# Logits out of the values' and output projections, and the queries' low half split once

## The chip, the cores and the metric

One core of a Trainium2 chip runs the kernel as one launch. The metric is the device time in microseconds (us), median of 3 runs. TensorE (PE) multiplies matrices, VectorE (DVE) and ScalarE (ACT) work element by element on the on-chip memory (SBUF) and on the matmuls' banks (PSUM), GpSimd (POOL) works on the SBUF, SyncE (SP) issues loads and stores. Each has its own queue in order; semaphores tie them.

## The reference, cut

A block with a mixture of experts (MoE), decayed causal attention and the same MoE again, on 8192 rows of 256:

```python
x = x + 0.5 * ffn(layernorm(x), wg, w_gate, w_down)   # logits = tokens @ wg, top 2 of 8 experts
x = x + attn(layernorm(x), Wq, bq, Wk, bk, Wv, bv, Wo, bo, gamma)
x = x + 0.5 * ffn(layernorm(x), wg, w_gate, w_down)
# attn, 8 sequences of 1024, 16 heads of 16:
#   scores = (q @ k^T) * causal * gamma[h]**query_index;  out = (scores @ v) @ Wo.T + bo
```

The second `ffn` needs, for each row after the attention, the logits over 8 experts. The kernel computes them within the attention from rows that aren't normalised: `wgc` is `wg` less its column means, so the layer norm's mean falls out, and the factor 1/std is applied later.

## The kernel before

Matmuls whose inputs must be exact in 32 bits are made of three of type fp32r: each operand is split into a high part (a copy to fp32r) and a low part (the difference), and `three` (line 67) adds high x high, low x high and high x low. A "split" is therefore a copy, mostly by ScalarE, and a subtraction, `split_low` on VectorE or a like one on GpSimd.

Stages: constants; `route_first` (logits and statistics of the input); the first `moe`, which also loads and splits the attention's weights (`w_next`, lines 598 to 674) before its loop; `attention`; the second `moe`. In `moe` the matmuls `L70` to `L72` into `f_ps_up` and `f_ps_out` run back to back over 8 experts.

`attention` (line 812) handles blocks of 512 rows, two for each sequence of 1024, b = 0 to 15. A block is four slots, t = 0 to 3, of 128 rows. The engines loop over the 8 sequences with 8 slots written out, j = 1 to 8 (so t = 1, 2, 3, 0, 1, 2, 3, 0); VectorE, ScalarE and GpSimd jump back behind j = 8. TensorE's program is unrolled. The slot of TensorE (line 1337), in order: `scores` of slot q (L1273, needs ScalarE's copies of the last scores, the values' bias, and at t = 0 the whole block's `kl` and `qx`), `outputs_within` and `outputs_before` of slot q-1 (L1299, L1284), `running_state` (L1332, not in j = 8), `keys_by_token` (L1308), transposes (L1229) of result rows at t = 0 and 1 (`turn_rows3`) or of the normalised rows of block b+2 at t = 2 and 3 (`turn_rows`), logits by expert at t = 2 (L164) and their transpose at t = 3 (L1369), `values` of slot q+1 (into `a_ps_w` bank 0, which VectorE must have emptied), `queries` of block b+1 at t = 0 and 1, `keys` at t = 1 and 2 (banks 2 and 3), and `result` of slot q-1 (into `a_ps_r`).

The queries (L1114, `qt`) are laid out for the score matmuls in `qx`: two planes for even and odd heads, the other head's rows zeroed by `pair_mask`, each in a high and a low part. For half k of the block ScalarE writes two high planes (`high_queries`, L996), VectorE two low planes (`low_queries`, L1121: mask times query, less the high plane). The keys (L1003 bias, L1006 high part) get their low part from GpSimd (`low_keys`, L939), which also applies the causal mask to half of the scores (`masked_scores`, L946): in slots t = 2 and 3 first the two masks, then `low_keys` of k = 0 and 1 for the next block.

ScalarE's slot (line 1035): square root (t = 0), `high_queries` (t = 1, 2), two score copies (L1011), `keys_by_token`, `rows3` (t = 0, 1) or `turned` (t = 2, 3), `logits_out` (t = 3), `heads` (L1015, high part of the outputs), `by_expert` (t = 2), `keys` (t = 1, 2), `normalised` (L984; t = 0, 2). VectorE's slot (line 1168): scores (L1135), `low_queries` (t = 1, 2), running state, `turned` (t = 2, 3), `heads` (low part), values' bias (L1129), roots (t = 0), `queries` (t = 0, 1), `projected` (L1157: residual and statistics of slot q-1), statistics of block b+3 (t = 2), variances (t = 3).

Of the kernel before, what the change touches and what calls it, by code (L numbers as in the profile page):

```python
# [6 lines left out]
F32 = mybir.dt.float32  # L7
# [166 lines left out]
def route_first(nc, c, x, acc, w, w_gate, w_down):  # L174


    with ExitStack() as ctx:
# [98 lines left out]
        def _(dve):  # L276
# [6 lines left out]
            last.then_inc(centred, 1)  # L283
            for b in range(NB):
# [62 lines left out]
def moe(nc, c, w, w_gate, w_down, table, acc, tag, x=None, x_meta=None, w_next=()):  # L347
# [5 lines left out]
    with ExitStack() as ctx:  # L353
# [243 lines left out]
        next_in, next_hi = sem("next_in"), sem("next_hi")  # L597
        block = ctx.enter_context(nc.Block())
# [17 lines left out]
        def _(pool):  # L616
# [23 lines left out]
            for n, (raw, name) in enumerate(zip(next_raw, "qkvo")):  # L640
                pool.wait_ge(next_hi, n + 1)
                nc.gpsimd.tensor_tensor(c["w_lo"][name][:], raw[:], c["w_hi"][name][:].bitcast(F32), ALU.subtract)
# [23 lines left out]
        def _(act):  # L666
# [6 lines left out]
            for raw, name in zip(next_raw, "qkvo"):  # L673
                nc.scalar.copy(c["w_hi"][name][:], raw[:]).then_inc(next_hi, 1)
# [25 lines left out]
        def _(dve):  # L700
# [26 lines left out]
            ch.link(nc.vector.memset(expert[:], 0.0))  # L727
            norm(0, GATHERS)
            dve.wait_ge(xh_ready, 1)
            slot_gates(0)  # L730
            split_low(nc, xl[0][:], ps_in[:], xh[0][:]).then_inc(xl_ready, 1)
            per = 2 * JB + 1
# [27 lines left out]
        def _(pe):  # L760
# [23 lines left out]

            pe.wait_ge(normed, 1)
# [3 lines left out]
            up(0, 0)  # L789
            with pe.Fori(0, E) as e:  # L790
# [21 lines left out]
def attention(nc, c, acc, bq, bk, bv, bo, table, out):  # L812
    with ExitStack() as ctx:
# [9 lines left out]
        def several(n, name, shape, dt=F32):  # L823
# [9 lines left out]
        xb, xr, x2 = (several(2, n, [P, TPB, D]) for n in ("xb", "xr", "x2"))  # L833
        xn = sb("xn", [P, TPB, D])
        xth, xtl = several(2, "xth", [P, KD, BLK], F32R), several(2, "xtl", [P, KD, BLK], F32R)
        xt3, lt = sb("xt3", [P, KD, BLK]), sb("lt", [P, P])
        qt, kt = several(2, "qt", [P, KD, BLK]), several(2, "kt", [P, KD, BLK])

        qx = several(2, "qx", [P, 2, KD, 2, BLK], F32R)
# [26 lines left out]
        t3_done, xt3_ready, lt_done, lt_ready, lg_done, lg_ready = (sem(n) for n in ("t3_done", "xt3_s", "lt_done", "lt_s",  # L866
                                                                                     "lg_done", "lg_s"))
# [18 lines left out]
        def _(sp):  # L886
# [3 lines left out]
            def load_residual(b, s):  # L890
                sp.dma_start(xr[s][:], xv[b]).then_inc(xr_in[s], 16)
# [3 lines left out]
            def slot(r, j):  # L895
                q, b, s, t = place(r, j)
                if t == 0:

                    sp.wait_ge(x2_ready, q + 1)
                    sp.dma_start(ov[b - 1], x2[1 - s][:]).then_inc(x2_out[1 - s], 16)  # L900
                    sp.dma_start(tv[b - 1], x2[1 - s][:]).then_inc(x2_out[1 - s], 16)
# [7 lines left out]
            with nc.allow_non_contiguous_dma(reason="two columns of biases"):  # L909
                sp.dma_start(bq_c[:], bq.rearrange("(k p) -> p k", p=P)).then_inc(b_in, 16)  # L910
                sp.dma_start(bk_c[:], bk.rearrange("(k p) -> p k", p=P)).then_inc(b_in, 16)
            sp.dma_start(bv_r[:], bv.unsqueeze(0).to_broadcast([P, D])).then_inc(b_in, 16)
# [18 lines left out]
        def _(pool):  # L931
            def add_bias(s, n):
                pool.wait_ge(xr_in[s], 16 * n)
                nc.gpsimd.tensor_tensor(xr[s][:], xr[s][:], bo_r[:].unsqueeze(1).to_broadcast([P, TPB, D]),
# [22 lines left out]

# [519 lines left out]
```

## Time and profile before

| | |
|---|---|
| median of 3 runs | 2246.93 us (2246.24 to 2247.21) |
| the profiled execution | 2245.46 us, its span 2243.7 us |
| TensorE busy in the span | 2033.0 us (91%) |
| VectorE, ScalarE, GpSimd | 1449.3 (65%), 852.2 (38%), 1211.2 us (54%) |
| first `moe`, first rows to last | about 108 to 902 us |
| attention | 902 to 1403 us |
| second `moe` | 1403 to 2244 us |

TensorE's busy share counts matmuls that overlap; their start times in the timeline tell more. A line of the timeline merges neighbours of one kind (x8: eight of them). A bracket at its end is the time in which the engine stood idle before it, and who released it.

### The profile page before, as it was taken

To read this page: it belongs to the slowest core of one execution; us is meant where nothing else is said; L and a number is where in the kernel's file an instruction comes from. 1 tells how busy PE (TensorE), PEld (TensorE's weight loads), DVE (VectorE), ACT (ScalarE), POOL (GpSimd) and SP (SyncE) were. 2 spreads that over 40 slices of the span, in tenths; PEclk is the share of its full clock that TensorE was granted. 3 is DMA by queue.
4 is the path that set the end of the run, shared out by engine and by line. 5 is a ranking of instruction groups with operands and counts; after the bars stand their busy time and mean duration, and the time that the engine had idled before them with its cause. 6 is when DMAs were issued, how large, how long until landed. Compare 5 with 4: busy or idle time off the path is not lost. (4 is left out here: it accounts for less than half of the span.)

```text
span 2243.7 us, 46108 instructions
## 1 busy us (share of the span) xinstructions
PE 2033.0 (91%) x17713; PEld 1774.2 (79%) x17715; DVE 1449.3 (65%) x3107; ACT 852.2 (38%) x1685; POOL 1211.2 (54%) x1057
## 2 busy tenths in 40 slices
PE   5469999999999997599999998379999999999996
PEld 4259999998999986477777776268999989999896
DVE  6846665666656665587877877946565665656655
ACT  4423332333323333455555554423332333323332
POOL 5176666666666666355555555154444544445444
PEclk9779999999999999799999999789999999999998
DMA  7722342333423333222222222422332423324233
GB/s 257 140 71 47 82 82 47 81 47 82 83 47 81 47 81 47 62 77 77 77 77 77 77 77 77 41 77 48 79 81 47 85 47 80 80 47 85 47 80 43
DMA packets 142698, 166.47 MB, mean 74 GB/s; under 512 B 32625, under 2 KB 129137, under 8 KB 142449
## 3 DMA queue, kind: packets, MB, share of 16 engines
q0 software_dynamic: 54272, 70.08, 19.3%
q1 hardware_dynamic: 87360, 84.55, 13.4%
q10 hardware_dynamic: 976, 10.50, 1.4%
q8 instruction: 74, 1.21, 0.2%
q14 instruction: 16, 0.12, 0.0%
HBM read 114.36 MB, written 61.21 MB: 78 GB/s over the span
## 5 line engine op out<-in xcount | busy, mean ns | idle before, releaser
L669 ACT ACTIVATE f_gelu<-f_ps_up 128x512 f32<-128x512 f32 x514 | 307.1, 598 | 974.2 <-PE f_ps_up L72 974.2
L714 DVE CAST f_gh<-f_gelu 128x512 fp32r<-128x512 f32 x514 | 242.6, 472 | 570.0 <-ACT f_gelu L669 566.8
L70 PE MATMUL f_ps_out<-f_wdh,f_gh 128*128 128x256 f32 x2048 | 575.1, 281 | 4.5 <-DVE f_gl L65 4.4
L71 PE MATMUL f_ps_out<-f_wdh,f_gl 128*128 128x256 f32 x2048 | 572.4, 280 | 0.0
L72 PE MATMUL f_ps_out<-f_wdl,f_gh 128*128 128x256 f32 x2048 | 571.0, 279 | 0.0
L70 PE MATMUL f_ps_up<-f_xh,f_wgh 128*128 128x512 f32 x1028 | 413.1, 402 | 5.6 <-DVE f_xl L65 5.6
L70 PEld LDWEIGHTS f_ps_out<-f_wdh,f_gh 128*128 128x128 f32 x2048 | 385.8, 188 | 34.5 <-DVE f_gl L65 12.4
L72 PE MATMUL f_ps_up<-f_xl,f_wgh 128*128 128x512 f32 x1028 | 407.8, 397 | 0.0
L71 PE MATMUL f_ps_up<-f_xh,f_wgl 128*128 128x512 f32 x1028 | 407.8, 397 | 0.0
L71 PEld LDWEIGHTS f_ps_out<-f_wdh,f_gl 128*128 128x128 f32 x2048 | 385.0, 188 | 22.9
L72 PEld LDWEIGHTS f_ps_out<-f_wdl,f_gh 128*128 128x128 f32 x2048 | 385.4, 188 | 0.0
L65 DVE TENSOR_TENSOR f_gl<-f_gelu,f_gh 128x512 fp32r<-128x512 f32 x514 | 357.6, 696 | 17.7
L946 POOL TENSOR_TENSOR a_ss<-a_ss,causal 128x512 f32<-128x512 f32 x130 | 184.5, 1440 | 159.7 <-ACT a_ss L1011 159.6
L658 POOL DMA_INDIRECT after_moe<-f_rows,f_idx_acc x128 | 213.1, 1665 | 56.2 <-issue 29.2
L658 POOL DMA_INDIRECT out_rows<-f_rows,f_idx_acc x128 | 211.2, 1650 | 56.4 <-issue 29.2
L72 PEld LDWEIGHTS f_ps_up<-f_xl,f_wgh 128*128 128x128 f32 x1028 | 193.8, 189 | 46.7
L70 PEld LDWEIGHTS f_ps_up<-f_xh,f_wgh 128*128 128x128 f32 x1028 | 193.9, 189 | 30.3 <-DVE f_xl L65 6.4
L71 PEld LDWEIGHTS f_ps_up<-f_xh,f_wgl 128*128 128x128 f32 x1028 | 194.3, 189 | 23.1
L621 POOL DMA_INDIRECT f_xg<-dispatch_rows,f_idx_row x128 | 132.4, 1034 | 57.9 <-issue 29.9
L621 POOL DMA_INDIRECT f_xg<-in_x,f_idx_row x128 | 127.8, 999 | 56.9 <-issue 29.3
L621 POOL DMA_INDIRECT f_xg<-token_gates,f_idx_row x128 | 127.2, 994 | 40.2 <-issue 40.2
L654 POOL COPY f_idx_acc<-f_slot_acc 128x4 int32 x64 | 14.5, 227 | 231.1 <-DVE f_rows L709 231.0
(232 smaller groups left out, 3168.1 us busy)
## 6 DMA issues: line engine op xcount, KB each, us to landing
f_wg_raw<-in_w_gate SPq DMA_DIRECT2D x18, 1024.0 KB, 5.0
f_wd_raw<-in_w_down SPq DMA_DIRECT2D x18, 1024.0 KB, 8.3
a_xb<-after_moe SPq DMA_DIRECT2D x20, 512.0 KB, 3.9
a_xr<-after_moe SPq DMA_DIRECT2D x18, 512.0 KB, 6.4
r_x<-in_x SPq DMA_DIRECT2D x16, 512.0 KB, 8.9
out_rows<-a_x SPq DMA_DIRECT2D x16, 512.0 KB, 4.0
dispatch_rows<-a_x SPq DMA_DIRECT2D x16, 512.0 KB, 5.7
f_xg<-in_x,f_idx_row POOLq DMA_INDIRECT x128, 2.8
```

Source lines behind the costliest of these rows:

```text
L65: return nc.vector.tensor_tensor(out, full, high.bitcast(F32), ALU.subtract)
L70: nc.tensor.matmul(out, ah, bh, start=first, stop=False)
L71: nc.tensor.matmul(out, al, bh, start=False, stop=False)
L72: return nc.tensor.matmul(out, ah, bl, start=False, stop=final)
L621: nc.gpsimd.indirect_dma_start(xg[s][:, t, cols], None, source, bass.IndirectOffsetOnAxis(ap=idx, axis=0)).then_inc(gathered[s], 16)
L654: nc.gpsimd.tensor_copy(idx_acc[:], slot_acc[:, bass.ds(n * TPB, TPB)]).then_inc(idx_set, 1)
L658: nc.gpsimd.indirect_dma_start(acc, bass.IndirectOffsetOnAxis(ap=idx_acc[:, t:t + 1], axis=0), rows[s][:, t, :], None, compute_op=ALU.add) ...
L669: nc.scalar.activation(g[s][:], ps_up[s][:], ACT.Gelu).then_inc(g_ready, 1)
L714: nc.vector.tensor_copy(gh[s][:], g[s][:]).then_inc(gh_ready, 1)
L946: nc.gpsimd.tensor_tensor(heads, heads, c["causal"][:].unsqueeze(1).to_broadcast([P, 2 * KD, CH]), ALU.mult).then_inc(masked, 1)
```

## The change

Logits. The output projection's weights `wo` get 8 more columns, Wo^T times `wgc`, computed once before the first expert's loop (four transposes and four small matmuls, a copy, a split). The values' weights `wv` get `wgc` itself as 8 more columns, so the values' matmul of the normalised rows gives the logits of the attention's input; VectorE multiplies them by the standard deviation kept for the block (`keep`), adds the output bias's share (`lg_bias`) and stores them as columns 256 to 263 of the residual tile `xr`. The output projection's 8 columns are added by `projected` in the same operation as its 256. One copy per block takes the logits out of `x2`. The transposes of result rows, the matmuls by expert, their transpose and all of their copies in the attention go.

Queries. ScalarE copies each half of the queries once to a high part `q2[:, 0]`, VectorE subtracts once to `q2[:, 1]`, and ScalarE writes all masked planes, high and low, from `q2`. ScalarE's `heads` moves to right behind its scores, VectorE's `heads` and `low_queries` behind the running state. The first block keeps the old way.

```diff
@@ route_first, DVE @@
+            dve.wait_ge(centred, 1)
+            ch.link(nc.vector.tensor_copy(c["w_hi"]["v"][:, :, D:], wgc[:, :, 0:E]))
+            split_low(nc, c["w_lo"]["v"][:, :, D:], wgc[:, :, 0:E], c["w_hi"]["v"][:, :, D:])
@@ moe, first one: PE, ahead of turn_in(0) @@
+                pe.wait_ge(next_in, 16 * len(w_next))
...
+                last.then_inc(wo_turned, 1)
+                pe.wait_ge(wo_t_ready, 1)
...
+                last.then_inc(wo_rated, 1)
@@ attention, ACT @@
             def high_queries(b, s, k):
                 act.wait_ge(q_taken, 2 * b + k + 1)
+                nc.scalar.copy(q2[:, 0, k], qt[s][:, k, :]).then_inc(qh_ready, 1)
+
+            def padded(b, s, k, part):
+                act.wait_ge((qh_ready, ql_ready)[part], 2 * b + k + 1)
                 for odd in range(2):
-                    last = nc.scalar.activation(qx[s][:, 0, k, odd, :], qt[s][:, k, :], ACT.Copy,
+                    last = nc.scalar.activation(qx[s][:, part, k, odd, :], q2[:, part, k].bitcast(F32), ACT.Copy,
                                                 scale=c["pair_mask"][:, odd * HD:odd * HD + 1])
-                last.then_inc(qh_ready, 1)
+                last.then_inc(qx_ready, 1)
...
                 scores(q, j % 2)
+                if not first:
+                    heads(q - 1, (j - 1) % 2)
                 keys_by_token(q + 1, (j + 1) % NV)
-                if t < 2 and not first:
-                    rows3(b - 1, t)
                 if t >= 2:
                     turned(b + 2, s, t - 2)
-                if t == 3:
-                    logits_out(b - 1)
-                if not first:
-                    heads(q - 1, (j - 1) % 2)
-                if t == 2:
-                    by_expert(b - 1)
                 if t in (1, 2):
+                    padded(b + 1, 1 - s, t - 1, 0)
                     keys(b + 1, 1 - s, t - 1)
+                if t in (2, 3):
+                    padded(b + 1, 1 - s, t - 2, 1)
                 if t in (0, 2):
                     normalised(b + 2, s, t // 2)
@@ attention, DVE @@
             def low_queries(b, s, k):
                 dve.wait_ge(qh_ready, 2 * b + k + 1)
-                for odd in range(2):
-                    last = nc.vector.scalar_tensor_tensor(qx[s][:, 1, k, odd, :], qt[s][:, k, :],
-                                                          c["pair_mask"][:, odd * HD:odd * HD + 1],
-                                                          qx[s][:, 0, k, odd, :].bitcast(F32), ALU.mult, ALU.subtract)
-                last.then_inc(ql_ready, 1)
-
-            def values(q, v):
+                split_low(nc, q2[:, 1, k], qt[s][:, k, :], q2[:, 0, k]).then_inc(ql_ready, 1)
+
+            def values(q, v, s, t):
+
                 dve.wait_ge(v_done, q + 1)
+                nc.vector.scalar_tensor_tensor(xr[s][:, t, D:], ps_w[0][:, D:D + E], keep[s][:, t:t + 1], lg_bias[:],
+                                               ALU.mult, ALU.add)
...
-                nc.vector.tensor_tensor(x2[s][:, t, :], ps_r[:, 0:D], xr[s][:, t, :], ALU.add).then_inc(x2_ready, 1)
+                nc.vector.tensor_tensor(x2[s][:, t, :], ps_r[:, 0:D + E], xr[s][:, t, :], ALU.add).then_inc(x2_ready, 1)
...
                 if t == TPB - 1:
                     ch.link(last)
                     ch.link(nc.vector.tensor_copy(mv3[:, bass.ds(TPB * b, TPB), :], mv3b[:]))
+                    nc.vector.tensor_copy(c["logits"][:, b + 1, :].rearrange("p (t e) -> p t e", e=E), x2[s][:, :, D:])
...
                 scores(q, j % 2)
+                if t == 3:
+                    ch.link(nc.vector.tensor_copy(keep[s][:], sd2[:]))
+                if j <= NR - 1 and not first:
+                    running_state(r, j - 1)
+                if not first:
+                    heads(q - 1, (j - 1) % 2)
                 if t in (1, 2):
                     low_queries(b + 1, 1 - s, t - 1)
-                if j <= NR - 1 and not first:
-                    running_state(r, j - 1)
                 if t >= 2:
                     turned(b + 2, s, t - 2)
-                if not first:
-                    heads(q - 1, (j - 1) % 2)
-                values(q + 1, (j + 1) % NV)
+                values(q + 1, (j + 1) % NV, nxt, (j + 1) % TPB)
@@ attention, PE @@
                 if t == 0:
                     pe.wait_ge(kl_ready, 2 * b + 2)
-                    pe.wait_ge(ql_ready, 2 * b + 2)
+                    if first:
+                        pe.wait_ge(ql_ready, KD)
+                    else:
+                        pe.wait_ge(qx_ready, 2 * KD * b)
...
-                    last = three(nc, ps_w[0][:, 0:D], xth[s][:, k, pos], xtl[s][:, k, pos],
+                    last = three(nc, ps_w[0][:, 0:D + E], xth[s][:, k, pos], xtl[s][:, k, pos],
                                  w_hi["v"][:, k, :], w_lo["v"][:, k, :], k == 0, k == KD - 1)
...
-                    last = three(nc, ps_r[:, 0:D], oth[p][:, k, :], otl[p][:, k, :],
+                    last = three(nc, ps_r[:, 0:D + E], oth[p][:, k, :], otl[p][:, k, :],
                                  w_hi["o"][:, k, :], w_lo["o"][:, k, :], k == 0, k == KD - 1)
```

At the attention's start there are, besides, one more load (`bo_c`, the output bias by columns), two small matmuls that give `lg_bias` (PE waits for VectorE's copy of it ahead of its first `keys_by_token`), and two copies to `keep`.

## Rows read from the trace of the kernel before

**Rows 1.** Timeline of TensorE, one turn: start, length, engine, line, operation, tiles, idle before.
```profile
1166.52 0.39 PE L1273 MATMUL a_ps_w<-a_qx,a_kh 32*128 32x256 f32 x4 [0.43 <-DVE a_qt L1114]
...
1168.85 0.60 PE L1229 MATMUL a_ps_t<-ident,a_x 128*128 128x128 f32 x4
1169.20 0.36 PE L70 MATMUL a_ps_w<-wvh,a_xth 128*128 128x256 f32 x1
...
1173.85 0.39 PE L1273 MATMUL a_ps_w<-a_qx,a_kh 32*128 32x256 f32 x4 [0.21 <-ACT a_kt L1003]
...
1187.96 0.39 PE L1273 MATMUL a_ps_w<-a_qx,a_kh 32*128 32x256 f32 x4
...
1202.83 0.39 PE L1273 MATMUL a_ps_w<-a_qx,a_kh 32*128 32x256 f32 x4 [0.16 <-ACT a_kt L1003]
...
1205.86 0.60 PE L1229 MATMUL a_ps_t<-ident,a_xn 128*128 128x128 f32 x4
...
1207.06 0.38 PE L70 MATMUL a_ps_w<-wvh,a_xth 128*128 128x256 f32 x1
...
1210.31 0.39 PE L1273 MATMUL a_ps_w<-a_qx,a_kh 32*128 32x256 f32 x4 [0.16 <-ACT a_kt L1003]
...
1215.72 0.36 PE L70 MATMUL a_ps_r<-woh,a_oth 128*128 128x256 f32 x1 [0.71 <-issue]
...
1216.59 0.39 PE L1273 MATMUL a_ps_w<-a_qx,a_kh 32*128 32x256 f32 x4
...
1219.36 0.60 PE L1229 MATMUL a_ps_t<-ident,a_x 128*128 128x128 f32 x4
...
1223.46 0.39 PE L1273 MATMUL a_ps_w<-a_qx,a_kh 32*128 32x256 f32 x4 [0.44 <-DVE a_qt L1114]
```
**Rows 2.** Instructions on the queries' planes: count, then least, median, most ns.
```profile
L1121 DVE SCALAR_TENSOR_TENSOR a_qx<-a_qt,pair_mask,a_qx x68: 739/1762/1849, 922.3 to 1376.3; 128x512 fp32r<-128x512 f32 x68
```
**Rows 3.** Timeline of ScalarE: a pair of planes, then its queue through t2's end.
```profile
1174.24 1.33 ACT L996 ACTIVATE a_qx<-a_qt,pair_mask 128x512 fp32r<-128x512 f32 x2
...
1209.48 0.69 ACT L1003 ACTIVATE a_kt<-a_ps_w,a_bk_c 128x512 f32<-128x512 f32 x1 [1.95 <-PE a_ps_w L72]
1210.20 0.62 ACT L1006 CAST a_kh<-a_kt 128x512 fp32r<-128x512 f32 x1
1210.72 1.09 ACT L984 ACTIVATE a_xn<-a_xb,a_nm,a_rs 128x256 f32<-128x256 f32 x2
1211.72 1.05 ACT L1011 COPY a_ss<-a_ps_w 128x512 f32<-128x512 f32 x2
```
**Rows 4.** Timeline of GpSimd: masking in a t2, masking and low keys in a t3.
```profile
1176.12 2.96 POOL L946 TENSOR_TENSOR a_ss<-a_ss,causal 128x512 f32<-128x512 f32 x2
...
1212.36 2.51 POOL L946 TENSOR_TENSOR a_ss<-a_ss,causal 128x512 f32<-128x512 f32 x2 [2.47 <-ACT a_ss L1011]
1214.83 1.27 POOL L939 TENSOR_TENSOR a_kl<-a_kt,a_kh 128x512 fp32r<-128x512 f32 x1
```
**Rows 5.** Timeline of TensorE and VectorE through t0 and the start of t1.
```profile
1163.01 0.19 PEld L70 LDWEIGHTS a_ps_w<-wvh,a_xth 128*128 128x128 f32 x1 [0.20 <-DVE a_ss L1135]
...
1164.99 0.40 PE L72 MATMUL a_ps_w<-a_xtl,wqh 128*128 128x512 f32 x1
...
1165.64 0.74 DVE L1114 SCALAR_TENSOR_TENSOR a_qt<-a_ps_w,a_bq_c,decay 128x512 f32<-128x512 f32 x1
...
1166.30 0.41 DVE L1157 TENSOR_TENSOR a_x<-a_ps_r,a_xr 128x256 f32<-128x256 f32 x1
...
1168.32 1.29 DVE L1135 TENSOR_TENSOR a_ss<-a_ps_w,causal 128x512 f32<-128x512 f32 x2 [0.50 <-DVE a_mv L1164]
```
**Rows 6.** Timeline of TensorE at the first expert stage's start.
```profile
123.10 1.97 PE L764 MATMUL f_ps_in<-ident,f_xg 128*128 128x128 f32 x8 [18.56 <-DVE f_xg L722]
```
**Rows 7.** Waits of SyncE at the attention's end: us, times, longest.
```profile
SPq L927 <- DMA a_xr<-after_moe: 1.4, 1, 1.4
```
**Rows 8.** Stages: window, length, busy us (count) of PE, PEld, DVE, ACT, POOL; PE clock; DMA share; GB/s.
```profile
924.00:928.00 4.00, 1.35 (x9) 1.03 (x8) 1.87 (x3) 2.62 (x5) 2.50 (x2) 0.88 0.00 0
```

## What the change will do to the time

> **Which views, in which order.** The stages come first. This change touches the attention; the two expert stages around it keep their loops. Within the attention I read TensorE's order of time for one turn of the loop: 8 slots of 128 positions, from one first score matmul at 1166.52 to the one eight slots later at 1223.46, so 56.94 us [rows 1], and there are 8 turns. TensorE is almost always at work, but its queue is in order, and four kinds of place in it wait for others. In the turn's two t3 slots it waits 0.71 us ahead of the output projection (1215.72) for the heads' low part, which VectorE makes after ScalarE. At the end of t0 it waits for the queries, at the end of t1 and t2 for the keys [rows 1]. So a matmul that goes is worth its length only if the wait behind it doesn't swallow it. I therefore write T for the first score matmul of a slot, V for the first matmul of its values, and follow for each slot what comes last. t is the slot's place in its block of four.
>
> **What goes from TensorE.** The block's old work for logits is 8 transposes of result rows (0.35 us for four: 1168.85 to 1169.20), then the matmuls by expert with their wait (1205.86 + 0.35 = 1206.21 to 1207.06, so 0.85), and one more transpose of about 0.3 [rows 1]. Together near 1.85 us a block, 16 blocks: 30 us. In return 12 matmuls a slot carry 264 columns, not 256. The values' six matmuls and the five of 512 columns behind them take 1.98 us from 1163.01 to 1164.99 [rows 5]; a matmul of 256 thus takes about 0.12, and 8 more columns 0.004, so 0.02 for six and 0.05 for twelve; I take 0.03 and 0.05 a slot where they stand in a chain. That is 3 us in all.
>
> **What goes from VectorE and comes to ScalarE.** The two masked low planes of the queries took 1.76 us each at the median and 0.74 at the least [rows 2]; four a block go, and two plain subtractions come. Their shape and two inputs in the SBUF are those of the old one's tensors, so I bound each between 0.7 and 1.8 us. VectorE gains 3.4 to 5.6 us a block. It adds four small operations of 128x8 (some 0.2 each), two copies and the waits of two links: under 1.5 us. ScalarE loses two copies of transposed rows, one of 128x128, one of 128x32 and the direct high planes, and gains the plain high copies and four pairs of masked planes. A pair is 1.33 us and the next operation begins 0.09 earlier, so 1.24 [rows 3]. ScalarE also takes the heads' high part right behind its scores. That ends the 0.71 us wait in t3 as it stands [rows 1], since VectorE then has the heads before the transposed rows, too. Neither engine is full; what matters is where the masked planes stand in ScalarE's queue.
>
> **The slot pair t2 and t3.** Take the block with T2 = 1202.83. Its transposes start 3.03 after it, take 0.35, and the values now follow at once: V2 = T2 + 3.38, where it was 4.23 [rows 1]. ScalarE adds the bias to the keys at 1209.48, 2.42 after V; I take 2.45 for the wider values. From there its queue is, before: high part of the keys 0.72 later, normalised rows 0.52 later, scores of t3 1.00 later; GpSimd starts its masking 0.64 later, and its two operations and the keys' low part end at 1214.83 + 1.27 = 1216.10 [rows 3, 4]. TensorE needed that for t0 at 1216.59 and had 0.35 to spare, with 0.14 for the signal (the keys' bias ends at 1210.17, the scores start at 1210.31). The change puts padded(k0, low) of 1.24 us between the keys' high part and the normalised rows of t2, ahead of the scores of t3. So the chain is
> V2 + 2.45 + 0.72 + 0.52 + 1.24 + 1.00 + 0.64 + 2.47 + 1.27 + 0.14 = V2 + 10.45,
> and the next t0 starts at T2 + 13.83. Before it was 13.76 in this block (to 1216.59) and 14.11 in the other (1173.85 to 1187.96) [rows 1]. TensorE itself would be done with t2 at T2 + 6.66 and with its work of t3 some 5.2 us later, so it idles near 1.9 us behind the projection of t3. The removed work of both slots, and the removed wait, end in the keys' low part on GpSimd, and the pair is worth almost nothing. ScalarE's own queue, the masked low plane of k1 at its end, is done before: scores at V2 + 5.93, 1.0 for them, three smaller copies of at most 0.52 each (the high part's) and 1.33 for the pair make V2 + 9.8 at the most; it doesn't decide.
>
> **t0.** The late start lets VectorE finish its variances of t3 before the scores arrive. The wait for the first score bank, which held the values in t0 (0.20 at 1163.01 [rows 5]), goes. Values start at T0 + 3.03 where the running state is updated, and at T0 + 2.77 in the loop's last slot, which has none (1216.59 to 1219.36 [rows 1]). The last query matmul begins 1.98 later and lasts 0.40; before, VectorE took the queries 0.25 after that (1165.64); with the heads earlier it takes them 0.04 after. Then 0.74, and 0.14 to TensorE: T1 = V + 1.98 + 0.40 + 0.03 + 0.04 + 0.74 + 0.14 = V + 3.33 [rows 5]. The slots are 6.36 and 6.10 us; the second was 6.87.
>
> **t1.** Behind the loop's end VectorE has to close the block's statistics before it takes the scores: from 1166.30 to 1168.32, 2.02 us [rows 5]. Its first bank is free 0.65 + 0.08 later, T1 + 2.53; 0.03 and up to 0.2 for the new copy of logits make 2.76. TensorE would be there at 1168.85 - 1166.52 = 2.33, but before came at 2.68 [rows 1]. So this slot loses 0.08, and 0.05 behind it (4.65 from values to the end): 7.46 for 7.33. In the other t1 no loop ends, values start at T + 3.03, and the slot is 7.73.
>
> **The sum.** 2 x 13.83 + 6.36 + 6.10 + 7.46 + 7.73 = 55.31 a turn, for 56.94: 1.63 less, times 8 is 13.0 us.
>
> **Outside the loop.** In the expert stage TensorE waits 18.56 us until 123.10 for gathered rows, and the new four transposes and four small matmuls for the output projection lie within that: 0 [rows 6]; if they came late, under 2 us. The first routing gets three tiny VectorE operations, 0 to 0.5 us. At the attention's start one more small load, a bias row through TensorE and VectorE, and a wait of TensorE ahead of its first transposed keys: operations of 0.2 us, four or five in a chain; I take 1 and keep 0 to 2.5. At its end, five dependent steps of logits go, but the stage is closed by SyncE, which waits to the last for a residual load [rows 7]: 0 gained.
> 13.0 - 1.0 = 12 us. Against the profiled run's 2245.46 us (span 2243.7) that is 2233.5; its median of three lies 1.5 us above, so 2235.
>
> **A rule of the skill weighed.** The old low planes doubled beside GpSimd's operations: 0.74 to 1.76 us, and GpSimd's pair went from 2.51 to 2.96 [rows 2, 4]. The Trainium skill (SBUF — State Buffer, Who interferes with whom) says why, and speaks against part of the relief: a VectorE instruction with two SBUF inputs and a GpSimd one that reads the SBUF exclude each other, and the new subtraction has two SBUF inputs as well. By that rule it is blocked by a whole GpSimd operation, while without it takes 0.7. For the sum both give the same: in t2 VectorE starts it near T + 3.5, and even at 1.95 us, with the transposed rows and the values' bias behind it, the values are there at T + 6.6, when the keys are.
>
> **Rivals.** First, **TensorE's own bound**: the chain over ScalarE and GpSimd has more slack than I read. Then t2 is 6.66 and t3 about 5.5 (transposed rows through ScalarE and VectorE, then the values' bias), 24.3 for the pairs, and the turn 52.0: 40 us less and 1 back, 2208. With GpSimd fast but ScalarE's planes last (V2 + 9.5 to 9.9 with the signal), the pairs save 0.5 to 1.0 each more than in my sum: at 0.75 it is 12 us in all, 2223. The old slack of 0.35 speaks against both, since 1.24 is put into that very chain.
> Second, **GpSimd gets slower**: if VectorE's operations of two SBUF inputs fall on the masking of t3, its two operations take 2.96 for 2.51 and the low part as much longer in proportion (0.2): 0.45 to 0.65 us in each of 16 blocks, 7 to 10 us, and 2242 to 2245. For it: the chain now runs on GpSimd. Against: in t3 VectorE's inputs are mostly from the PSUM.
> Third, **slower than before by TensorE's clock**: granted 1.2 GHz in place of 2.4 after the new idle stretch of 1.9 us. At the attention's start it did so: in four us of which TensorE was busy for 1.35, the mean granted clock was 0.88 [rows 8]. What the array does at half clock takes twice as long; 3 us of it per block cost 1.5 x 16 = 24 us, 2259. It decides from 1.5 us of slow clock a block (0.75 x 16 = 12). Against: the idle ahead of t3's projection is 0.71 now [rows 1], and the rest of a block, 25 us, is dense. The Trainium skill (TensorE: Matmul & The Clock Gate, Loop structure matters more than you think) has the clock lowered by long idle stretches between matmuls; by that rule the long one of each block is what to watch.
>
> **Chances.** The forecast 0.62; TensorE's bound or ScalarE's 0.16; GpSimd slower 0.12; the clock 0.06; another wait that costs more 0.04. My case alone is 2228 to 2242 from the bounds above. The range of eight in ten takes in part of both neighbours: 2214 to 2247. A measurement tells 0.2%, 4.5 us, from no change: faster has my case and the first rival's and a little of the second's, 0.82; the same 0.10; slower 0.08.
>
> **What would show it.** Right: in t3 TensorE's only long idle is ahead of the score matmuls of t0, near 1.9 us, released by GpSimd's low keys; ScalarE's scores of t3 begin near T + 2.7, where they began at 1.4; the heads' wait is gone; t0 near 6.3. Wrong: that idle under 1 us (first rival), GpSimd's pair over 2.7 in t3 (second), a granted clock under 1.00 in the loop (third), t1 behind the loop's end over 7.8.

## The result and the profile after

| | before | after |
|---|---|---|
| device time, median (range) | 2246.57 us (2245.53 to 2247.98) | 2241.39 us (2235.86 to 2243.90) |
| ratio of after to before | | 0.9974, 95% interval 0.9965 to 0.9983 |
| the profiled execution | 2245.46 us, span 2243.7 | 2243.90 us, span 2242.2 |

Faster by 0.26%: 5 us of the 12 that were forecast. The spread tells the first part of the story: after's runs lie over 8 us, before's over 2.5.

The page of the kernel after, its span and the busy time of each engine (share of the span, instructions):

```profile
span 2242.2 us, 45375 instructions
PE 2017.3 (90%) x17308; PEld 1769.3 (79%) x17310; DVE 1417.9 (63%) x3182; ACT 894.3 (40%) x1715; POOL 1207.7 (54%) x1057
```
The work moved as the diff says: 16 us less on TensorE, 31 less on VectorE, 42 more on ScalarE. How little of it shows in the time is a matter of order.

TensorE's order of time after, for the stretch that answers to [rows 1]. The first row is a t0, then follow t1, t2 with its transposes and values, t3 with its projection, and t0 again:

```profile
1162.90 0.39 PE L1315 MATMUL a_ps_w<-a_qx,a_kh 32*128 32x256 f32 x4 [1.98 <-POOL a_kl L975]
...
1168.91 0.39 PE L1315 MATMUL a_ps_w<-a_qx,a_kh 32*128 32x256 f32 x4 [0.21 <-DVE a_qt L1140]
...
1176.33 0.39 PE L1315 MATMUL a_ps_w<-a_qx,a_kh 32*128 32x256 f32 x4
...
1179.36 0.60 PE L1271 MATMUL a_ps_t<-ident,a_xn 128*128 128x128 f32 x4
1179.72 0.37 PE L70 MATMUL a_ps_w<-wvh,a_xth 128*128 128x264 f32 x1
...
1182.97 0.39 PE L1315 MATMUL a_ps_w<-a_qx,a_kh 32*128 32x256 f32 x4
...
1187.42 0.40 PE L70 MATMUL a_ps_r<-woh,a_oth 128*128 128x264 f32 x1
...
1190.34 0.39 PE L1315 MATMUL a_ps_w<-a_qx,a_kh 32*128 32x256 f32 x4 [1.91 <-POOL a_kl L975]
```
t3 begins at 1182.97 and t0 at 1190.34; the projection is done by 1188.4, and TensorE stands idle for 1.91 us until GpSimd's low keys come. In [rows 1] it waited 0.71 ahead of the projection and not there. The other engines behind that idle, ScalarE and then GpSimd (what answers to [rows 3, 4]):

```profile
1182.13 0.69 ACT L1043 ACTIVATE a_kt<-a_ps_w,a_bk_c 128x512 f32<-128x512 f32 x1 [0.31 <-PE a_ps_w L72]
1182.85 0.62 ACT L1046 CAST a_kh<-a_kt 128x512 fp32r<-128x512 f32 x1
1183.38 1.33 ACT L1036 ACTIVATE a_qx<-a_q,pair_mask 128x512 fp32r<-128x512 f32 x2
1184.62 1.08 ACT L1020 ACTIVATE a_xn<-a_xb,a_nm,a_rs 128x256 f32<-128x256 f32 x2
1185.60 1.04 ACT L1051 COPY a_ss<-a_ps_w 128x512 f32<-128x512 f32 x2
```
```profile
1186.24 2.52 POOL L982 TENSOR_TENSOR a_ss<-a_ss,causal 128x512 f32<-128x512 f32 x2 [2.43 <-ACT a_ss L1051]
1188.72 1.27 POOL L975 TENSOR_TENSOR a_kl<-a_kt,a_kh 128x512 fp32r<-128x512 f32 x1
```
The keys are taken at 1182.13, but the pair of masked low planes (1183.38) and the norms stand ahead of the scores, which come at 1185.60. GpSimd has nothing to do for 2.43 us, masks, and only then makes the low keys, though their input was there at 1183.5.

**Slot lengths.** All 63 slots from the second on, as differences of the first score matmuls, in us, eight a turn. Here two turns of after, and one of the kernels below each:

```
                      t1    t2    t3    t0    t1    t2    t3    t0    turn
after, from 1113.62  7.42  6.63  7.29  6.27  7.60  6.64  7.43  6.01  55.29
after, from 1225.65  7.43  6.63  7.44  7.62  7.60  6.64  7.28  7.55  58.19
```
The two turns differ in t0 alone. Of the 15 slots t0 behind a t3, 9 take 6.0 to 6.3 us and 6 take 7.5 to 7.8. What happens in the long ones, two views of the one at 1218.12: the timeline of TensorE, and windows (length, busy us of PE, PEld, DVE, ACT, POOL, then PE's granted clock, DMA share, GB/s). The fourth window is of a short t0, the last one of the idle ahead of the long t0 at 1247.0:

```profile
1218.12 0.39 PE L1315 MATMUL a_ps_w<-a_qx,a_kh 32*128 32x256 f32 x4 [1.82 <-POOL a_kl L975]
...
1219.04 1.58 PE L1341 MATMUL a_ps_o<-a_ss,a_vx 128*32 128x128 f32 x32
1220.55 1.08 PE L1326 MATMUL a_ps_o<-a_qt,a_state 32*32 32x128 f32 x16
```
```profile
1218.20:1219.00 0.80, 0.80 (x24) 0.70 (x24) 0.65 (x5) 0.00 (x0) 0.00 (x0) 1.00 0.00 0
1219.00:1222.70 3.70, 3.70 (x57) 2.86 (x54) 1.83 (x5) 1.91 (x5) 2.50 (x2) 0.56 0.02 4
1222.70:1225.50 2.80, 2.74 (x16) 2.25 (x15) 1.55 (x6) 1.09 (x2) 0.00 (x0) 0.97 0.00 0
1190.40:1196.30 5.90, 5.90 (x108) 4.94 (x108) 4.03 (x15) 3.00 (x7) 2.53 (x2) 1.00 0.01 3
1246.75:1247.00 0.25, 0.00 (x0) 0.00 (x0) 0.25 (x2) 0.00 (x0) 0.00 (x0) 0.55 0.00 0
```
In the slot at 1218.12 the clock is still full while the scores run, falls over 1 us after work has resumed, is at 1.2 GHz for most of the next 3.7 us (0.56 in the mean, where 0.50 is that level) and rises again. In four of the six long slots it fell so, 1.2 to 1.5 us behind the first score matmul; in the other two it fell 0.1 and 0.2 us before it, while TensorE still stood idle (the last window). The slot at 1190.34, behind 1.91 us of idle, has 1.00 throughout.

**The account of the profiled runs**, by stretch, after less before: attention starts 0.8 us later (902.87 for 902.10); from there to the second slot 41.2 for 36.8 us, +4.4; the 63 slots from there to the last first score matmul 444.0 for 449.2, -5.2; from there to the attention's end 13.6 for 15.2, -1.7; the second expert stage the same. The six long slots hold 8.9 us (1.49 + 1.51 + 1.52 + 1.52 + 1.36 + 1.54 over the short ones of their place): without them the loop would have given 14 us. This is the slowest of after's 12 runs, and a faster one may hold fewer. The slow clock is also in the start: it is at 1.2 GHz until 943.0 in after, until 939.1 in kernel 1 below, and after's first slot takes 7.67 us there for 6.72 (the window of that slot):

```profile
936.40:944.08 7.68, 6.48 (x39) 4.82 (x40) 2.84 (x7) 2.56 (x6) 2.52 (x2) 0.57 0.00 0
```

### The profile page after: what moved, and what is told of

Its sections match the earlier page's. It is cut to its first block and busy times, and to the rows that moved or that the text cites. A ratio compares the mean times of both kernels' runs of the same rounds, so it can differ in the third digit from the quotient of the medians.

```text
span 2242.2 us, 45375 instructions
## 1 busy us (share of the span) xinstructions
PE 2017.3 (90%) x17308; PEld 1769.3 (79%) x17310; DVE 1417.9 (63%) x3182; ACT 894.3 (40%) x1715; POOL 1207.7 (54%) x1057
## 3 DMA queue, kind: packets, MB, share of 16 engines
q1 hardware_dynamic: 87632, 84.55, 13.6%
## 5 line engine op out<-in xcount | busy, mean ns | idle before, releaser
L982 POOL TENSOR_TENSOR a_ss<-a_ss,causal 128x512 f32<-128x512 f32 x130 | 171.1, 1338 | 154.5 <-ACT a_ss L1051 154.5
L627 POOL DMA_INDIRECT f_xg<-dispatch_rows,f_idx_row x128 | 133.1, 1040 | 57.9 <-issue 29.9
L627 POOL DMA_INDIRECT f_xg<-token_gates,f_idx_row x128 | 132.6, 1036 | 40.4 <-issue 40.4
```

The lines of the kernel that those rows point to most:

```text
L627: nc.gpsimd.indirect_dma_start(xg[s][:, t, cols], None, source, bass.IndirectOffsetOnAxis(ap=idx, axis=0)).then_inc(gathered[s], 16)
L982: nc.gpsimd.tensor_tensor(heads, heads, c["causal"][:].unsqueeze(1).to_broadcast([P, 2 * KD, CH]), ALU.mult).then_inc(masked, 1)
```

## The experiments

Times are medians of 4 runs (10 in kernel 4); each ratio is to before, run on the same chip. Before's own median lay between 2244.9 and 2246.6 us from chip to chip, so some differences between two kernels are also given as the difference of their distances to before. Where an expectation speaks of 7 slow slots of 16, the right count is 6 of 15.

**1. The masked low planes out of ScalarE's way.** Against after:

```diff
                 if t in (1, 2):
                     padded(b + 1, 1 - s, t - 1, 0)
+                if t == 1:
+                    padded(b + 1, 1 - s, 0, 1)
+                if t in (1, 2):
                     keys(b + 1, 1 - s, t - 1)
-                if t in (2, 3):
-                    padded(b + 1, 1 - s, t - 2, 1)
+                if t == 3:
+                    padded(b + 1, 1 - s, 1, 1)
```


> The changed kernel, but ScalarE writes the masked low planes of k = 0 in t1, ahead of its wait for the keys, and no longer at the end of t2. Theory (the plane ahead of the scores of t3 delays GpSimd's low keys): the idle of 1.9 us ahead of the score matmuls of t0 goes, t3 falls from 7.28 to near 5.5, the turn from 55.2 to near 52, and the granted clock in the loop is 1.00; with the 26 us of the slots and some 10 of the clock near 2206 us. Rival (GpSimd or another engine is late there anyway): t3 stays above 7 and the time within 5 us of 2241.

Measured: 2212.87 us (2212.20 to 2213.27), ratio 0.9858 (0.9842 to 0.9875). Its turn is 52.7 us, t3 6.08, every t0 6.0 to 6.3. That is 28.5 us below after (26.8 by the distances to before) for one pair of operations moved by a slot. The profiled runs are 31.3 us apart: 1.21 us in each of 16 t3 is 19.4, the slow clock that doesn't come in the loop 8.9, and the start 3.2. t3 did not reach 5.5, as the timelines of ScalarE, GpSimd and TensorE there say:

```profile
1167.58 1.04 ACT L1051 COPY a_ss<-a_ps_w 128x512 f32<-128x512 f32 x2
```
```profile
1168.22 2.54 POOL L982 TENSOR_TENSOR a_ss<-a_ss,causal 128x512 f32<-128x512 f32 x2 [1.33 <-ACT a_ss L1051]
1170.72 1.28 POOL L975 TENSOR_TENSOR a_kl<-a_kt,a_kh 128x512 fp32r<-128x512 f32 x1
```
```profile
1172.34 0.39 PE L1318 MATMUL a_ps_w<-a_qx,a_kh 32*128 32x256 f32 x4 [1.07 <-POOL a_kl L975]
```
The low keys are still last, by 1.07 us, because they stand behind the masks.

**2. The idle filled.** Against after, 12 unused matmuls on PE ahead of the scores of each t0; they add work and change no result:

```diff
+                if t == 0 and not first:
+                    pe.wait_ge(xtl_ready, 2 * b + 4)
+                    for n in range(FILL):
+                        nc.tensor.matmul(ps_t[:, 0].rearrange("p t i -> p (t i)"), w_hi["q"][:, 0, 0:P],
+                                         w_hi["k"][:, 0, :], start=True, stop=True)
```


> The changed kernel with 12 more matmuls of 256 columns (results unused) in TensorE's idle ahead of the score matmuls of t0, about 1.4 of the 1.9 us. Theory (the clock falls after that idle, and this is why some t0 slots take 7.5 us for 6.0 or 6.3): every t0 is under 6.4, the granted clock is 1.00 in the loop, and the time falls by about 10 us to 2231 with a smaller spread, though TensorE has more work. Rival (the long t0 come from memory traffic or VectorE): t0 slots of 7.5 us stay, 2241.

Measured: 2233.10 us (2231.69 to 2233.60), ratio 0.9947 (0.9931 to 0.9964). The order is that of after, t3 is 7.31 us, and all 15 slots t0 are short. The same window of the loop, after and then this kernel (columns as above):

```profile
960.00:1380.00 420.00, 381.50 (x6308) 316.42 (x6301) 310.28 (x828) 279.86 (x551) 229.23 (x164) 0.98 0.26 77
```
```profile
960.00:1380.00 420.00, 406.55 (x6649) 339.12 (x6648) 317.02 (x849) 285.40 (x562) 234.61 (x168) 1.00 0.26 78
```
More matmuls, 8.3 us less time (6.6 by the distances to before), and a granted clock of 1.00 in place of 0.98. The slow clock is what the change loses in its loop, and it comes from the idle.

**3. The low keys ahead of the masks.** Against after, GpSimd makes the low keys of k = 1 first in t3:

```diff
+                if t == 3:
+                    low_keys(b + 1, 1 - s, 1)
                 masked_scores(q, j % 2)
...
-                if t in (2, 3):
-                    low_keys(b + 1, 1 - s, t - 2)
+                if t == 2:
+                    low_keys(b + 1, 1 - s, 0)
```


> The changed kernel, but in t3 GpSimd makes the keys' low part before its two maskings. Theory: GpSimd falls out of the chain and ScalarE's masked plane of k = 1 is what t0 waits for: V2 + 9.5 in place of V2 + 10.45, t3 near 6.4, idle near 1.0, the turn 1.8 shorter; 14 us from the slots and part of the clock's 10: near 2222. Rival (the low keys aren't what t0 waits for): no change, 2241.

Measured: 2217.85 us (2216.86 to 2220.07), ratio 0.9879 (0.9862 to 0.9895). t3 is 6.08, but t0 takes 6.5 for 6.27 and 6.01: the masks now end later. It breaks the same chain in another place, and TensorE then waits 0.6 us at the end of t3, for ScalarE's planes. I had expected t3 near 6.4 and 2222 us.

**4. The bias load last.** Against after, the load of `bo_c` is issued behind those of the residual rows, and VectorE's product with it stands behind the first block's low queries:

```diff
-                sp.dma_start(bo_c[:], bo.rearrange("(k p) -> p k", p=P)).then_inc(b_in, 16)
...
...
             for b in range(2):
                 load_residual(b, b)
+            with nc.allow_non_contiguous_dma(reason="two columns of biases"):
+                sp.dma_start(bo_c[:], bo.rearrange("(k p) -> p k", p=P)).then_inc(bo_rated, 16)
```


> The changed kernel, but the load of the output bias by columns is issued behind the residual loads, and only VectorE's products with it wait for it. Theory (that load of 4-byte elements holds up the loads of the bias rows, for which ScalarE's first root waits 2.95 us): the first score matmul comes 2.8 us earlier, 2238.5. Rival (the start is late for another reason): the same start, 2241.

Measured: 2242.86 us (2237.00 to 2248.77), ratio 0.9990 (0.9980 to 1.0000). Inconclusive by its time: the loop is that of after, with six slow slots of 15 again, and their spread covers the 3 us at stake. By the profile the root waits 0.38 us in place of 2.95, but VectorE now stands 2.47 us at the product (924.76) and TensorE 3.40 behind it, so the first score matmul is 32.1 us behind the attention's start for 33.5. The wait was moved more than removed.

**5. The logits alone.** The queries' planes as before: ScalarE writes masked high planes from the queries, VectorE four masked low planes a block.

```diff
-                nc.scalar.copy(q2[:, 0, k], qt[s][:, k, :]).then_inc(qh_ready, 1)
...
                 for odd in range(2):
...
+                    last = nc.scalar.activation(qx[s][:, 0, k, odd, :], qt[s][:, k, :], ACT.Copy,
                                                 scale=c["pair_mask"][:, odd * HD:odd * HD + 1])
-                last.then_inc(qx_ready, 1)
+                last.then_inc(qh_ready, 1)
...
```


> The changed kernel with the queries' planes as before: ScalarE two masked high planes, VectorE two masked low planes. Theory (what limits the changed kernel is the planes' place on ScalarE, what limited the old one VectorE's planes): t3 near 5.5, but VectorE's 3.5 us of planes delay the values' bias, so t2 is near 8.2 and t1 near 8.0; the turn near 56.4, no idle near 1.9 us, clock 1.00; with 4 us lost at the start near 2246. Rival (the logits' part alone is worth its 30 us of matmuls): 2220.

Measured: 2222.75 us (2221.60 to 2223.56), ratio 0.9898 (0.9882 to 0.9915). My theory is refuted and its rival holds: the change without its second part is worth four times the whole (22.2 us for 5.2). VectorE's planes, 3.27 us a pair at 1168.48, delay t2 (6.9 to 8.2 us, a wait of 0.4 to 1.5 for the values), but nothing stands ahead of the scores of t3, which takes 5.7:

```profile
PE a_ps_w L1309 <- DVE a_vx L1151: 13.1, 15, 1.5
PE a_ps_w L1309 <- POOL a_kl L975: 10.5, 16, 0.9
```
These are waits of TensorE in the loop: us in total, times, longest. The second was 27.9 us in after, with the same count less one.

**6. The queries alone**, on the kernel before: the high copy, the one subtraction and ScalarE's planes, and the new places of the heads and of `low_queries`, with the logits as they were. ScalarE's slot, cut:

```diff
                 scores(q, j % 2)
+                if not first:
+                    heads(q - 1, (j - 1) % 2)
...
                 if t in (1, 2):
+                    padded(b + 1, 1 - s, t - 1, 0)
                     keys(b + 1, 1 - s, t - 1)
+                if t in (2, 3):
+                    padded(b + 1, 1 - s, t - 2, 1)
```


> The kernel before with the queries' part alone (and the new places of the heads and low planes): one high copy, one subtraction, all masked planes by ScalarE. Theory: values of t2 stay at T + 4.23, and the chain behind them is 10.45 long, so t2 and t3 take 14.7 for 13.9; with t0 and t1 slightly shorter the turn is near 57.9, 8 us more in 8 turns, and some of the clock's loss on top: 2252 to 2262. Rival (the relief of VectorE is worth something by itself): below 2242.

Measured: 2255.48 us (2254.53 to 2258.01), ratio 1.0049 (1.0032 to 1.0065), as expected: a turn of 57.9 to 58.1 us. Its idle at the end of t3 is 1.26 to 1.46 us, and no t0 is slow. Logits and queries by themselves are -22.2 and +10.5 us, together -11.7; after with its idle filled is 11.8 below its before. So the two parts add up, and the slow clock is what only their sum has, since only there the idle grows to 1.9. One reserve: kernels 5 and 6 both have the heads in their new places, so their sum counts that move twice, and no kernel has it alone.

**7. Both orders mended.** Edits 1 and 3 together.

> Both re-orderings together: ScalarE writes the masked low planes of k = 0 in slot t1, and GpSimd makes the low keys of k = 1 ahead of its masks in t3. In the kernel with the early planes alone TensorE still waited 1.07 us at the end of t3 for the low keys (GpSimd idle until ScalarE's scores of t3, then 2.54 + 1.28 us); in the kernel with the low keys first it waited 0.6 us for ScalarE's masked planes instead. Theory (the rest of the wait is GpSimd's order, and planes that are early are not late): t3 at 5.5 to 5.7 us, t0 at 6.3 to 6.5, the turn at 52.2, and 2209 us. Rival (the two waits are one, ScalarE's own string of work in t3, and either edit takes out the whole of it): t3 stays at 6.1, the turn at 52.7 to 53.3, and 2213 to 2218 us.

Measured: 2210.19 us (2209.80 to 2211.86), ratio 0.9846 (0.9829 to 0.9862); t3 is 5.63, t0 6.5, the turn 52.5. The theory holds within 0.3 us a turn. The row behind t3 now names the third in line:

```profile
1169.81 0.39 PE L1320 MATMUL a_ps_w<-a_qx,a_kh 32*128 32x256 f32 x4 [0.54 <-ACT a_qx L1038]
```

**8. The root that waits for biases it doesn't read.** Against kernel 7:

```diff
-            act.wait_ge(b_in, 16 * 5)
             root(0)
...
                 normalised(1, 1, half)
+            act.wait_ge(b_in, 16 * 5)
             for k in range(KD):
                 act.wait_ge(q_taken, k + 1)
```


> The kernel of e7, with ScalarE's wait for the five bias loads moved from ahead of its first square root to behind the second block's norms, where it first reads a bias. In the kernel after, that root started 2.95 us late, behind the load of the output projection's bias. Theory (the root needs no bias, so the third load of single columns costs the start those 2.95 us through this one wait): from the attention's first instruction to its first score matmul 33.5 goes to 30.6 us, and the time is that of e7 less 2.9 us, some 2206 us. Rival (the next thing late is the loads themselves, which delay the residual rows or VectorE's products with that bias): under 1 us less than e7.

Measured: 2207.97 us (2207.40 to 2208.16), ratio 0.9833 (0.9816 to 0.9849), the best here, 2.2 us below kernel 7, for the 2.9 expected. ScalarE at the attention's start, in after, in kernel 7 and in this one:

```profile
908.85 1.28 ACT L1015 ACT_TABLE_LOAD   x1 [22.08 <-DVE a_sd L1120]
913.08 0.20 ACT L1015 ACTIVATE a_sd<-a_sd 128x4 f32<-128x4 f32 x1 [2.95 <-DMA a_bo_r<-in_bo]
```
```profile
910.75 0.20 ACT L1017 ACTIVATE a_sd<-a_sd 128x4 f32<-128x4 f32 x1 [1.08 <-DMA a_bo_r<-in_bo]
```
```profile
902.54 1.28 ACT L1017 ACT_TABLE_LOAD   x1 [15.94 <-PEq L356]
908.50 0.20 ACT L1017 ACTIVATE a_sd<-a_sd 128x4 f32<-128x4 f32 x1 [4.68 <-DVE a_sd L1125]
```
The load's wait is 1.1 to 1.2 us in the kernels 1, 2 and 7 and 2.95 in the profiled run of after, so that run's start was a late one. With the wait moved, the table is also loaded 6 us ahead of the root, not right in front of it, and from attention start to first score matmul it is 28.5 us for 31.2.

**9 and 10. Idle put back in.** Against kernel 1, GpSimd writes zeros to a buffer of its own, 128x1024 in kernel 9 and 128x2048 in kernel 10, ahead of the low keys in t3:

```diff
+                if t == 3:
+                    nc.gpsimd.memset(spare[:], 0.0)
                 if t in (2, 3):
                     low_keys(b + 1, 1 - s, t - 2)
```


> The kernel of e1 (2213 us, TensorE idle 1.07 us at the end of each t3, no slot t0 at the slow clock), with one write of zeros by GpSimd to a buffer of its own (128x1024, some 0.95 us by the 0.98 us that its write of 128x1056 took) between the masks and the low keys of every t3. TensorE's idle becomes the 1.9 to 2.0 us of the kernel after. Theory (the length of the idle decides whether the clock falls, not this kernel's order): t3 at 7.0 us, some of the 16 slots t0 at 7.5 us and the others at 6.0 to 6.3, and 2213 + 15 x 0.95 = 2227 us, plus 1.5 us for each slow slot, up to 2240. Rival (the slow slots of the kernel after have another cause): 2227 us, all t0 at 6.0 to 6.3.

> As e9, with 128x2048 elements (some 1.9 us): TensorE idles some 3 us at the end of each t3. Theory (the longer the idle, the surer the clock falls): all 15 slots t0 behind it at 7.5 us or more, so 2213 + 15 x (1.9 + 1.5) = 2264 us. Rival (no relation to the idle's length): 2213 + 15 x 1.9 = 2242 us with t0 at 6.0 to 6.3, or a share of slow slots no greater than the 7 of 16 of the kernel after, up to 2252 us.

Measured: 2229.05 us (2227.07 to 2230.00), ratio 0.9924 (0.9908 to 0.9941), and 2255.92 us (2254.65 to 2258.09), ratio 1.0050 (1.0033 to 1.0067). Waits of TensorE in the loop of kernel 9, then of kernel 10:

```profile
PE a_ps_w L1321 <- POOL a_kl L976: 30.1, 16, 2.0
```
```profile
PE a_ps_w L1321 <- POOL a_kl L976: 40.8, 15, 2.9
```
In kernel 9 t3 is 6.95 and 2 of 15 slots t0 are slow (7.74 and 7.78): with 16 t3, 16 x 0.87 + 2 x 1.5 = 17 us over kernel 1, for 16.2 measured. In kernel 10 t3 is 7.8 and 10 of 15 are slow, 16.1 us over the short ones: with 16 x 1.72, 44 us, for 43 measured. One of its ten takes 8.97 us, 2.7 over a short one: there the clock fell 0.6 us before the scores and was still at 1.2 GHz six us later (PE's clock is the third number from the right):

```profile
1368.00:1374.00 6.00, 6.00 (x94) 4.81 (x95) 1.96 (x5) 2.02 (x5) 2.50 (x2) 0.50 0.01 3
```
The slow slots follow the idle and not something else in the kernel after. Kernel 9 is as the theory has it, but with fewer falls than after has at the same idle (27.9 us in 15 there, 30.1 in 16 here). Kernel 10 lies between the theory (all 15, 2264 us) and the rival (2242 to 2252): in these runs the longer idle had more falls, and not in every turn.

**11. The queries' part, priced in the right order.** Kernel 5 with edit 3:

> The kernel of e5 (the logits' part alone, the queries' planes as before, 2222.75 us) with GpSimd's low keys of k = 1 ahead of its masks in t3, as in e3 and e7. In e5 TensorE waited 0.62 to 0.67 us at the end of t3 for these low keys and 0.4 to 1.3 us in t2 for VectorE's values. Theory (VectorE's masked low planes, four operations with two inputs per block, are what the change's second part takes away, and their price stays whatever GpSimd's order is): t3 at 5.1 to 5.3 us, t0 some 0.2 to 0.4 longer, t2 still 6.9 to 8.2, so 2217 to 2220 us: the queries' part, with its order mended (e7, 2210.2 us), is worth 7 to 10 us. Rival (the queries' part is worth nothing in any order): e11 at 2211 us or less.

Measured: 2221.64 us (2220.97 to 2225.19), ratio 0.9897 (0.9881 to 0.9914). It gains 1 to 2 us on kernel 5, where I expected 3 to 6: t3 is 5.5 for 5.7, t0 6.6 to 6.7 for 6.4 to 6.5, and t2 still waits up to 1.4 us for VectorE. So VectorE's masked planes hold it there, by these waits; the queries' part, +10.5 us on the kernel before, is -11.4 us (2210.19 less 2221.64) where nothing of ScalarE's stands in the way.

**12. The two losses together.** Edits 2 and 8 on after:

> The kernel of e2 (the change with unused matmuls in the idle, 2233.1 us) with ScalarE's wait for the bias loads moved behind the second block's norms, as in e8. Theory (the two losses are separate, and add up): 2233.1 less 2.2 (e7 to e8, by the medians) to 2.7 us (by the profiles), so 2230.4 to 2230.9 us: of the 12 us forecast for the change as it stands, less the 8.3 us of the clock and the 2 to 3 us of this wait, what is left over is the rest of the start. Rival (the start's price is hidden where the first slots are filled): over 2232 us.

Measured: 2229.69 us (2229.04 to 2230.46), ratio 0.9927 (0.9910 to 0.9943), 3.4 us below kernel 2 (16.0 below its own before, where kernel 2 is 11.8 below its own; the profiled runs are 2.5 apart). The losses add up, with the 2.2 to 2.7 that I expected or somewhat more.

## Why the prediction was right and wrong

The measured 2241.39 us lies in the range that I gave to my case alone (2228 to 2242), but what put it there, 6 us above the forecast, is the slow clock, which that case left out. That it still falls inside is luck: kernel 2, which has my case without the clock, is at the forecast's 12 us. Two of the signs that I listed came together, the one for my case (one long idle in t3, near 1.9 us, released by the low keys) and the one for the third rival (a granted clock under 1.00 in the loop, 0.98).

**The chain of t2 and t3 held**, link by link. From V2 = 1179.72: keys at +2.41 (2.45), high part 0.72, planes 0.53 later, norms 1.24 later, scores 0.98 later (1.00), GpSimd 0.64, its masks 2.48, low keys 1.27: done at 1189.99. Only the signal to TensorE, 0.35, was more than my 0.14. The pair is 13.92 us in most turns, for 13.83; the idle 1.8 to 2.0, for "near 1.9"; t0 6.27 and 6.01, for 6.36 and 6.10; t1 7.42 and 7.60, for 7.46 and 7.73. A turn with no slow slot is 55.14 to 55.29 us, for 55.31. Kernel 2, which has only such turns, lies 11.8 us below its before; I forecast 12.

**The step that failed is the third rival**, TensorE's clock after that idle. I had its place, its cause and the point to watch, and priced it as one thing that happens in all 16 blocks for 3 us of array work, 24 us, at 0.06; the forecast took it at nothing. It happens in 6 of 15 and costs 1.36 to 1.54 us each: 8.9 us by the slots of the profiled run, 6.6 to 8.3 by kernel 2. The 6 to 7 us between forecast and result lie in this term; in kernel 2, which is without it, the misses at the start and at the end nearly cancel. I argued "against" from an idle that was 0.71 and in another place [rows 1], and from the dense rest of the block; the idle that my own sum made, 1.9 us, had a row to compare with, in the trace of before at the attention's start. There TensorE waits 2.08 us ahead of its first scores, and 1.5 us later the clock is at half:

```profile
932.36 0.39 PE L1273 MATMUL a_ps_w<-a_qx,a_kh 32*128 32x256 f32 x4 [2.08 <-DVE a_vx L1129]
```
```profile
933.90:937.20 3.30, 2.97 (x10) 2.71 (x11) 1.46 (x5) 1.42 (x5) 2.51 (x2) 0.50 0.00 0
```
The work ahead of that wait is less dense than in the loop, so the row didn't settle the term, but it wanted a range and not a zero. The Trainium skill (TensorE: Matmul & The Clock Gate, Loop structure matters more than you think) has it that the loop nest decides whether matmuls stay warm, and shows a wait of 8 us that cools them; here waits a quarter as long did it in part of the turns.

**The start** was forecast at 1 us (0 to 2.5). Kernels 1, 2 and 7, which start as after does, are 1.2 to 1.3 us longer than before from the attention's start to the second slot (38.0 to 38.1 for 36.8); the profiled run of after was 4.4 longer. I had counted the new operations of the start in TensorE's and VectorE's chains, but not ScalarE's wait for all biases, which before doesn't show and one more load brings: 1.1 to 3 us. Not all of it is lost against before, where the statistics that the root needs come 0.8 to 0.9 us later. The root comes 8.2 us behind the attention's start in before, 8.4 to 8.5 in the kernels 1, 2 and 7, 10.2 in the profiled run of after, and 6.0 in kernel 8, which takes the wait away. So of after's 4.4 us the late root is 2.1 and the longer first slot, at the slow clock, 1.1. In kernel 1 they are 0.3 and 0.2 of 1.2 us, which leaves 0.7 for the rest; that this is the new operations is by exclusion and not shown. **The end**, forecast at 0, gained 1.7 us: the rows go out 6.4 us behind the last slot's start for 7.2, and SyncE's last wait [rows 7] is 0.9 us for 1.4. The 0.8 us by which the attention starts later agree with "0 to 0.5" for the routing only roughly.

**The other rivals.** TensorE's own bound (52.0 us a turn, 2208 us) is not what after does, but it is what its work allows: kernels 7 and 8 have 52.5 and 2210 and 2208. GpSimd slower: not so, 2.52 us for its pair in t3. Its planes: the new subtraction takes 0.68 to 1.70 us, median 1.36, of the 0.7 to 1.8 I allowed. In t2, under GpSimd's masks:

```profile
1179.71 1.70 DVE L65 TENSOR_TENSOR a_q<-a_qt,a_q 128x512 fp32r<-128x512 f32 x1
```
```profile
1179.57 3.00 POOL L982 TENSOR_TENSOR a_ss<-a_ss,causal 128x512 f32<-128x512 f32 x2
```
Both are longer than alone (0.68 and 2.5), as [rows 2, 4] had it for the old planes. The rule that I weighed (SBUF — State Buffer, Who interferes with whom, in the Trainium skill) agrees with them in kind, but the subtraction is 1.02 us longer, less than one of the two masks; none of it reached the path.

**What I didn't see** is what the parts are worth. I read that the new planes would stand in the critical chain, and priced them with the rest. I never asked what the change would be without them: 22 us (kernel 5), or with them a slot earlier: 32 us (kernel 1).

## What to carry to other kernels

Where a change removes work from one engine and the path turns out to run through a neighbour's queue, price each part alone and in each place of that queue: here the queries' part cost 17 to 19 us with its low planes behind the keys' high part in t2 (after less kernel 5) and gave 10 us with them one slot earlier (kernel 1 less kernel 5). A wait that a sum puts on TensorE is not paid by its length alone, so give the clock behind it a partial price where the idle is longer than any that the loop had before (here nothing came of up to 1.5 us, and something from 1.8 on). And a wait for a group of loads belongs in front of the first instruction that reads one, not at the head of the engine's program.

## What the hardware showed beyond that

- **The clock falls in a part of equal turns.** Idle of TensorE ahead of t0, and slow slots behind it: 1.0 to 1.1 us, 0 of 15 (kernel 1); 1.3 to 1.5, 0 of 15 (kernel 6); 1.8 to 2.1, 6 of 15 (after and kernel 4) and 2 of 15 (kernel 9); 2.6 to 2.9, 10 of 15 (kernel 10). Each row is one execution. In kernel 10 all seven t0 that a loop turn ends with are slow and 3 of the 8 others. What picks the turn among equal idles stays open.
- **It mostly falls after the idle, not in it**: in 4 of after's 6 slow slots it is full for the scores, then half for most of 3.7 us while the array is busy without a gap; in the other 2 it falls in the last 0.1 to 0.2 us of the idle. A slow stretch therefore shows as long rows of good work (1.58 us for 32 matmuls that take 1.08), and not as idle.
- **It may make a kernel's time spread**: 8 us over after's 12 runs and 12 us over the 10 of kernel 4, where before has 2.5 to 4 us over 12 and 13. The mean granted clock goes along: 0.955 in after's slowest run and 0.958 in its fastest, 0.953 and 0.957 in those of kernel 4. But kernels 9 and 10, which have slow slots too, spread over 3 us in 4 runs, no more than the others, so the spread alone doesn't tell.
